# A two-layer sequence kernel: layer-norm statistics of the last shared tiles moved around the low parts, keys and values ahead of x2 on ScalarE, output projection in bf16 pairs

## The chip, the cores and the metric

One Trainium2 chip, one of its cores. The metric is the device time of one execution of the program in microseconds (us), the median of several runs; the profile comes from one execution of its own.

## The reference

4096 tokens (4 sequences of 1024) of width 256 in f32 go through a bucketed linear attention and a mixture of experts, each followed by a residual add and a layer norm.

```python
qkv = x @ W_qkv.T                                   # 16 heads of 16
q = softmax(q, -1) * 16 ** -0.5 ;  k = exp(k)       # buckets of 64 tokens
context = cumsum(k_bucket^T v_bucket), shifted by one bucket
attn = q @ context / max(q . cumsum(sum k), 1e-6)
x = layernorm(x + attn @ W_out.T)
logits = x @ router_w.T + router_b ;  top 2 of 8, gates renormalised
y = ffn_shared(x) + sum over the 2 experts of gate * ffn_e(x)     # 256 -> 1024 -> 256, tanh gelu
out = layernorm(x + y)
```

## The kernel before

**Engines and waits.** Every engine runs a program written by hand, in order; semaphores alone tie them together. Nothing is scheduled by a tool, so the order of the lines in each engine's function is the order in which it works.

**Precision.** Most products take f32 operands as a high and a low bf16 part and add three bf16 products (`terms`: high x high, high x low, low x high). ScalarE (ACT) writes the high part, and VectorE (DVE) or GpSimd (POOL) subtracts it from the f32 value for the low part. The output projection of stage A (L576) is the exception that matters here: it multiplies f32 operands.

**Stage A** (to about 204 us) is a software pipeline over 32 tiles of 128 tokens. In step t TensorE (PE) does the second context product of tile t-1 and the transposes of `eq` (L536) and `attn` (L542), the logits (L547), the projection of q and then of k and v of tile t (L516), the transpose of x2 (L527), the numerators (L566), a context product (L507) and the output projection `WO` of tile t-2 (L576), which the next step's context product (L507) follows. In the same step ScalarE does `eq` = exp(q - max) (L668), `x2` and its high part (L677, L679), exp of the keys and a copy of the values (L686 to L688), a copy of x2T (L652), the high part of one 576 KB piece of the weights (L694), and copies of the transposed eq and attn (L658, L662). VectorE takes the maximum and subtracts it (L777, L780), adds the router's bias (L786), does `shift` (L793, which waits for GpSimd's reciprocal root, L1059), the denominators (L797 to L801), the attention output (L809), the residual add (L817) and its statistics (L819, L822). GpSimd does the reciprocal root (L1059), low parts (L1048, L1053, L1067) and L1070.

**Stage B** is 55 feed-forward tiles of 256 tokens: 11 shared ones, 39 of the experts, and 5 shared ones at the end (the "last shared tiles", j = 0 to 4). A tile is 48 matmuls of L603 into the banks `H` (eight groups of six, one for each `f`), a gelu of each group on ScalarE (L723), after each second one the high part (L711, `high`), VectorE's low part (L949, `low(i, g)`, g = 0 to 3), 48 matmuls of L622 into `Y` (twelve for each g, which wait for `low` of that g), and `outputs`, VectorE's residual add (L967). Two limits on running ahead matter: the gelu of f = 4 waits for `low` of g = 0 and that of f = 6 for `low` of g = 1 (`hf` has two buffers), and the L603 group of f waits for the gelu of f - 4 (four banks).

**The final layer norm** is laid over the last shared tiles. `pairs` lists 16 units m of 256 tokens: five are the `own` results of the last tiles, eleven (`acc`) are loaded from memory. Their turn is: none in tile j = 0, four each in j = 1, 2 and 3 (`own` of tile j-1 first, then three `acc`), three in j = 4, and the last after it. For each m VectorE does two BN_STATS (L993), two BN_AGGR (L996) and a small add of eps (L998, `cve`); GpSimd raises to the power -0.5 (L1135, `crstd`), and one m later normalises the first half (L1139); VectorE makes `cshift` (L1003, `shifts`), which waits for `crstd`; ScalarE normalises the second half (L733). ScalarE's L733 for all m of a tile stand behind that tile's gelus and ahead of the next tile's.

Of the kernel before, what the change touches and what calls it, by code (L numbers as in the profile page):

```python
# [55 lines left out]
REGION = 13424 + 512  # L56
# [25 lines left out]
def build(nc, xT_d, x_d, wqkv_d, wout_d, ffn_d, b1_d, b2_d, rw_d, const_d, out_d):  # L82
    with ExitStack() as ctx:
# [62 lines left out]
        attnT = [carve("A", D) for _ in range(2)]  # L146
        s = [carve("A", D) for _ in range(2)]
        x2T = carve("A", D)
        qmax = carve("A", HEADS)
# [54 lines left out]
        s_ekz, s_shift = sem("s_ekz"), sem("s_shift")  # L204
# [24 lines left out]
        s_last = sem("s_last")  # L229
# [266 lines left out]
        def _(pe):  # L496
# [33 lines left out]
            def step(t, k):  # L530
# [7 lines left out]
                if live(t, 2):  # L538
                    wait(pe, s_attn, t - 1)
                    wait(pe, s_aTe, t - 2)  # L540
# [29 lines left out]
                if live(t, 2):  # L570
                    if isinstance(t, int) and t == 2:
                        pe.wait_ge(s_w0, 48)
                    wait(pe, s_aTe, t - 1)
                    wait(pe, s_res, t - 2)
                    for g in range(KC):
                        mm = pe.matmul(WO[:, 0:D], attnT[k % 2][:, g * P:(g + 1) * P], wout[:, g, :],  # L576
                                       start=(g == 0), stop=(g == KC - 1))
                    mm.then_inc(s_wo, 1)
# [60 lines left out]
        def _(act):  # L639
# [14 lines left out]
            def step(t, k):  # L654
# [4 lines left out]
                if live(t, 2):  # L659
                    wait(act, s_attnT, t - 1)  # L660
                    wait(act, s_wo, t - 3)
                    act.activation(attnT[k % 2], ATT[:, 0:D], ACT.Copy).then_inc(s_aTe, 1)  # L662
                if live(t, -1):
                    split_x(t + 1, (k + 1) % BT if isinstance(t, int) else k + 1)
                if live(t, 0):
                    wait(act, s_qsub, t + 1)
                    wait(act, s_eqT, t - 1)
                    act.activation(eq[k % 2], qs, ACT.Exp).then_inc(s_expq, 1)  # L668
                if not live(t, 0):
# [11 lines left out]
                if live(t, 0):  # L681
                    wait(act, s_kv, t + 1)
                    wait(act, s_ctx, 2 * (t - 1))
                    if isinstance(t, int) and t == 0:
                        act.wait_ge(s_ekz, 1)
                    act.activation(ek[k % 2][0][0:BUCKET], KV[0:BUCKET, 0:D], ACT.Exp).then_inc(s_expk, 1)  # L686
                    act.activation(ek[k % 2][1][BUCKET:P], KV[BUCKET:P, 0:D], ACT.Exp).then_inc(s_expk, 1)
                    act.activation(vx[k % 2][:, :, 0:P], KV[:, D:2 * D].rearrange("p (g n) -> p g n", g=KC),  # L688
                                   ACT.Copy).then_inc(s_vc, 1)
# [62 lines left out]
        def _(dve):  # L752
# [14 lines left out]
            def step(t, k):  # L767
# [20 lines left out]
                if live(t, 3):  # L788
# [4 lines left out]
                    dve.tensor_scalar(shift[o], mv[o][:, 0:1], rstd[o], -1.0, ALU.mult, ALU.mult).then_inc(s_shift, 1)  # L793
                if live(t, 1):
# [189 lines left out]
            def statistics(m):  # L984

                token_tile, src, own = pairs[m]
                if own is None:
                    dve.wait_ge(ld_acc[token_tile], 16)
                for h in range(2):
# [198 lines left out]
```

## Time and profile before

| | us |
|---|---|
| median of 3 runs (lowest, highest) | 807.51 (807.48, 809.8) |
| the profiled execution's own time | 807.86 |
| its span, first to last instruction | 805.7 |
| PE busy in the span | 775.2 (96%) |
| ACT, POOL, DVE busy | 473.1, 414.5, 378.2 |
| PE busy in 100 to 150 us (stage A) | 49.83 |
| PE busy in 760 to 806 us (last shared tiles, end) | 35.18 |

The span is 2.2 us shorter than the execution's own time, which in turn is 0.35 us above the median. A busy share near one says that an engine is the bound of a stretch only if it is not waiting inside its "busy" rows; matmuls are pipelined and their rows overlap by some 0.1 us, so distances between starts are the durations to use.

### The profile page before, as it was taken

Reading aid. Unit: us, or ns where it says so; the run is one execution under the profiler, and the core shown is the slowest. Engines: PE = TensorE matmul, PEld = TensorE weight load, DVE = VectorE, ACT = ScalarE, POOL = GpSimd, SP = SyncE. Lnnn points to the kernel's source line nnn. Section 1 sums busy time; section 2 is a strip of 40 time slices with the busy share of each in tenths; the row PEclk is TensorE's granted clock in tenths of the full one; section 3 lists DMA queues with packets and bytes.
Section 4 is the critical chain, followed back from the end, with each engine's and each line's share of the span. In section 5 each row is a group of like instructions: output and inputs, shape, how many; then the busy total and the mean of one; then the engine's idle time right before and its main releaser. Section 6 shows DMA issues by size and latency. Waiting matters only on the chain.

```text
span 805.7 us, 22979 instructions
## 1 busy us (share of the span) xinstructions
PE 775.2 (96%) x6628; PEld 650.6 (81%) x6629; DVE 378.2 (47%) x1012; ACT 473.1 (59%) x1033; POOL 414.5 (51%) x470
## 2 busy tenths in 40 slices
PE   5999999998799999999999999999999999999986
PEld 3777777776688888888888888888888888888875
DVE  4666666675743333343433433433343343333574
ACT  4788787886355555555555555555555555555564
POOL 2878787887077883133344433333334344433364
PEclk9999999999799999999999999999999999999998
DMA  7777787896389994234444444433444444343853
GB/s 234 232 246 248 229 245 242 263 278 182 106 248 253 272 262 123 58 59 63 65 65 65 65 57 56 63 59 61 64 65 65 65 65 56 57 62 51 234 118 119
DMA packets 141331, 109.20 MB, mean 136 GB/s; under 512 B 76016, under 2 KB 129776, under 8 KB 141296
## 3 DMA queue, kind: packets, MB, share of 16 engines
q1 hardware_dynamic: 126992, 90.08, 42.6%
q0 software_dynamic: 14304, 18.69, 14.3%
q8 instruction: 18, 0.29, 0.2%
q14 instruction: 17, 0.14, 0.1%
HBM read 49.60 MB, written 44.71 MB: 117 GB/s over the span
## 4 chain that ended last, share of the span: by engine, by line
PE 89%; DVE 4%; issue 2%; POOL 2%; ACT 1%; DMA 1%; SPq 0%; DVEq 0%; POOLq 0%; ACTq 0%
PE bank L603 34%; PE bank L622 33%; PE bank L516 8%; PE bank L507 5%; PE bank L576 3%; PE bank L566 2%; PE bank L547 1%; DVE region L993 1%; DVE region L949 1%; PE bank L527 1%; PE bank L536 1%; PE bank L542 1%; DMA const<-in_const 1%; POOL region L1139 1%; ACT region L711 1%
## 5 line engine op out<-in xcount | busy, mean ns | idle before, releaser
L723 ACT ACTIVATE region<-bank,b 128x256 f32<-128x256 f32 x440 | 206.6, 470 | 266.4 <-PE bank L603 222.0
L603 PE MATMUL bank<-region,weights 128*128 128x256 bf16 x2640 | 300.7, 274 | 1.8 <-DVE logits L786 0.3
L622 PE MATMUL bank<-weights,region 128*128 (+1 forms) x2640 | 299.4, 273 | 3.1 <-DVE region L949 3.0
L603 PEld LDWEIGHTS bank<-region,weights 128*128 (+1 forms) x2640 | 256.5, 98 | 39.6 <-issue 6.4
L622 PEld LDWEIGHTS bank<-weights,region 128*128 128x128 bf16 x2640 | 255.3, 98 | 38.3 <-DVE region L949 5.6
L949 DVE TENSOR_TENSOR region<-region 128x512 bf16<-128x512 f32 x220 | 152.9, 695 | 231.4 <-ACT region L711 231.3
L1121 POOL DMA_INDIRECT residual_rows<-region,row_slot x78 | 124.5, 1596 | 158.5 <-DVE region L981 142.5
L711 ACT ACTIVATE region<-region 128x512 bf16<-128x512 f32 x220 | 136.9, 622 | 1.7
L1107 POOL TENSOR_SCALAR row_slot<-mark,const 128x1 int32<-128x1 f32 x78 | 30.3, 395 | 117.3 <-DMA residual_rows<-region,row_slot 103.6
L516 PE MATMUL bank<-region 128*128 128x512 bf16 (+1 forms) x384 | 69.5, 332 | 7.8 <-DMA const<-in_const 7.8
L1053 POOL TENSOR_TENSOR weights<-region,weights 128x1152 f32 (+1 forms) x32 | 75.9, 2373 | 0.0
L1093 POOL DMA_INDIRECT slot_rows_split<-region,slot_i x64 | 66.3, 1035 | 18.1 <-issue 14.9
L977 DVE TENSOR_TENSOR region<-bank,region 128x256 f32<-128x256 f32 x78 | 29.5, 420 | 83.7 <-PE bank L622 83.7
L516 PEld LDWEIGHTS bank<-region 128*128 128x128 bf16 x384 | 38.2, 105 | 25.9 <-DMA const<-in_const 7.5
L507 PE MATMUL bank<-region 128*128 128x136 f32 x256 | 45.7, 301 | 2.0 <-ACT region L688 1.4
L507 PEld LDWEIGHTS bank<-region 128*128 128x128 f32 x256 | 34.0, 189 | 16.4 <-issue 8.6
L694 ACT ACTIVATE weights<-region 128x1152 f32 (+1 forms) x32 | 37.3, 1164 | 2.2 <-DMA region<-in_ffn 2.1
L576 PE MATMUL bank<-region 128*128 128x256 f32 x128 | 33.0, 380 | 0.6 <-ACT region L662 0.6
L668 ACT ACTIVATE region<-region 128x256 f32<-128x256 f32 x32 | 13.3, 417 | 33.2 <-DVE region L780 33.2
L1059 POOL TENSOR_TENSOR region<-region,const 128x1 f32<-128x1 f32 x32 | 17.6, 549 | 27.9 <-DVE region L774 27.9
L1048 POOL TENSOR_TENSOR region<-region 128x256 bf16<-128x256 f32 x32 | 21.4, 670 | 16.0 <-ACT region L644 14.3
L758 DVE TENSOR_TENSOR region<-bank,const 128x272 f32<-128x272 f32 x60 | 26.5, 441 | 4.8 <-PE bank L507 3.7
(103 smaller groups left out, 569.9 us busy)
## 6 DMA issues: line engine op xcount, KB each, us to landing
region<-in_ffn SPq DMA_DIRECT2D x32, 576.0 KB, 4.8
slot_rows_split<-zero SPq DMA_DIRECT2D x39, 258.0 KB, 4.6
region<-token_rows_split SPq DMA_DIRECT2D x16, 512.0 KB, 6.5
region<-residual_rows SPq DMA_DIRECT2D x27, 256.0 KB, 6.9
region<-in_b SPq DMA_DIRECT2D x39, 128.0 KB, 3.2
region<-in_xT SPq DMA_DIRECT2D x16, 256.0 KB, 4.4
region<-in_x SPq DMA_DIRECT2D x32, 128.0 KB, 4.6
token_rows_split<-region SPq DMA_DIRECT2D x32, 128.0 KB, 4.3
```

What stands on the lines that cost most here:

```text
L507: mm = pe.matmul(ctx_ps[:, g, :], ek[k % 2][r][:, g * P:(g + 1) * P], vx[k % 2][:, g, :], start=(k == 0 and r == 0 and g == 0), stop=(k == ...
L516: mm = pe.matmul(out, xs[k % 2][:, xp * KC + c, :], wqkv[wp][:, c, lo:hi], start=(n == 0 and c == 0), stop=(n == len(terms) - 1 and c == K ...
L576: mm = pe.matmul(WO[:, 0:D], attnT[k % 2][:, g * P:(g + 1) * P], wout[:, g, :], start=(g == 0), stop=(g == KC - 1))
L603: mm = pe.matmul(H[f % 4][:, 0:TILE], weights(part * ALL_W + c * FF + f * P, P), XT[p][:, xpart * KC + c, :], start=(m == 0 and c == 0), s ...
L622: mm = pe.matmul(Y[h][:, 0:D], src[:, f, h * P:(h + 1) * P], w2, start=(f == 0 and part == 0 and src is hh), stop=(f == FC - 1 and src is hl))
L694: act.activation(w_part(t, 0), stage[k % 2], ACT.Copy).then_inc(s_wh, 1)
L711: act.activation(hh[:, 2 * g:2 * g + 2].rearrange("p f n -> p (f n)"), hf[g % 2], ACT.Copy)\
L723: act.activation(hf[f // 2 % 2][:, f % 2 * TILE:(f % 2 + 1) * TILE], H[f % 4][:, 0:TILE], ACT.Gelu_apprx_tanh, bias=bias).then_inc(s_g, 1)
L949: dve.tensor_tensor(hl[:, 2 * g:2 * g + 2].rearrange("p f n -> p (f n)"), hf[g % 2], hh[:, 2 * g:2 * g + 2].rearrange("p f n -> p (f n)"), ...
L1053: pool.tensor_tensor(w_part(t, 1), stage[k % 2], w_part(t, 0), ALU.subtract).then_inc(s_wl, 1)
L1093: pool.indirect_dma_start(slot_d, bass.IndirectOffsetOnAxis(ap=slot_i[:, c, k:k + 1], axis=0), sc_f[q][:, t, :], None).then_inc(st_sc[q], 16)
L1121: pool.indirect_dma_start(res_d, bass.IndirectOffsetOnAxis(ap=idx_s[p][:, h:h + 1], axis=0), yo[p][:, h, :], None, compute_op=ALU.add).the ...
```

## The change

It has three parts. In the last shared tiles the two statistics operations of the first m now stand ahead of `low` of g = 0, its aggregates behind it, one statistics operation of the second m behind each of g = 1 and g = 2, and everything else (the second m's aggregates, the third and fourth m, all shifts) behind g = 3; the eps add goes to GpSimd for all m but the last. In stage A ScalarE's three operations on keys and values stand ahead of x2. And the output projection takes attn and the weights as high and low bf16 parts: six bf16 matmuls in place of two f32 ones, a low part of attnT on VectorE behind `shift`, and two operations of GpSimd at the start that split the weights.

```diff
-                    wait(pe, s_aTe, t - 2)
+                    wait(pe, s_aTl, t - 2)
...
+                        pe.wait_ge(s_woh, 2)
-                    wait(pe, s_aTe, t - 1)
+                    wait(pe, s_aTl, t - 1)
                     wait(pe, s_res, t - 2)
-                    for g in range(KC):
-                        mm = pe.matmul(WO[:, 0:D], attnT[k % 2][:, g * P:(g + 1) * P], wout[:, g, :],
-                                       start=(g == 0), stop=(g == KC - 1))
+                    for n, (ap, wp) in enumerate(terms):
+                        for g in range(KC):
+                            mm = pe.matmul(WO[:, 0:D], attnT[k % 2][:, ap, g * P:(g + 1) * P], wout_s[wp][:, g, :],
+                                           start=(n == 0 and g == 0), stop=(n == len(terms) - 1 and g == KC - 1))
...
-                    act.activation(attnT[k % 2], ATT[:, 0:D], ACT.Copy).then_inc(s_aTe, 1)
+                    act.activation(attnT[k % 2][:, 0, :], ATT[:, 0:D], ACT.Copy).then_inc(s_aTe, 1)
...
+                if live(t, 2):
+
+                    wait(dve, s_aTe, t - 1)
+                    dve.tensor_tensor(attnT[k % 2][:, 1, :], ATT[:, 0:D], attnT[k % 2][:, 0, :], ALU.subtract)\
+                        .then_inc(s_aTl, 1)
...
+                if isinstance(t, int) and t == 0:
+                    pool.wait_ge(s_w0, 48)
+                    pool.tensor_copy(wout_s[0], wout).then_inc(s_woh, 1)
+                    pool.wait_ge(s_woh, 1)
+                    pool.tensor_tensor(wout_s[1], wout, wout_s[0], ALU.subtract).then_inc(s_woh, 1)
...
-            def statistics(m):
+            def statistics(m, h):
...
+                wait(dve, s_cmv, 2 * (m - 1) + h + 1)
+                dve.bn_stats(cstats[h], src[:, h, :]).then_inc(s_cst, 1)
+
+            def moments(m):
+
                 for h in range(2):
                     dve.wait_ge(s_cst, 2 * m + h + 1)
                     dve.bn_aggr(cmv[m][:, h, :], cstats[h]).then_inc(s_cmv, 1)
-                dve.wait_ge(s_cmv, 2 * (m + 1))
-                dve.tensor_scalar(cve[m], cmv[m][:, :, 1], EPS, None, ALU.add).then_inc(s_cve, 1)
...
                 for g in range(4):
+                    for part in between.get(g - 0.5, ()):
+                        part()
                     low(i, g)
                     for part in between.get(g, ()):
                         part()
...
+                work = []
+                for m in due:
+                    work += [functools.partial(statistics, m, 0), functools.partial(statistics, m, 1),
+                             functools.partial(moments, m)]
+                    if m > due[0]:
+                        work.append(functools.partial(shifts, m - 1))
+                work += [functools.partial(shifts, m) for m in due[-1:]]
                 tile(TAIL + j, (TAIL + j) % 2, None,
-                     {g: work[len(work) * g // 4:len(work) * (g + 1) // 4] for g in range(4)}, own=j)
+                     {-0.5: work[0:2], 0: work[2:3], 1: work[3:4], 2: work[4:5], 3: work[5:]}, own=j)
...
-                    pool.wait_ge(s_cve, m + 1)
+                    if m + 1 < len(pairs):
+                        pool.wait_ge(s_cmv, 2 * (m + 1))
+                        pool.tensor_scalar(cve[m], cmv[m][:, :, 1], EPS, None, ALU.add).then_inc(s_cve, 1)
+                        pool.wait_ge(s_cve, m + 1)
+                    else:
+                        pool.wait_ge(s_cve_last, 1)
```

VectorE in last shared tile j = 1, from its first low part on, as it stood before (L949 is `low`, L993 statistics, L996 aggregates, L998 the eps add, L1003 `shifts`):

```order
L949 TENSOR_TENSOR region<-region 128x512
L993 BN_STATS region<-region 128x6 x2
L996 BN_AGGR region<-region 128x2 x2
L998 TENSOR_SCALAR region<-region 128x2
L993 BN_STATS region<-region 128x6 x2
L996 BN_AGGR region<-region 128x2 x2
L998 TENSOR_SCALAR region<-region 128x2
L949 TENSOR_TENSOR region<-region 128x512
L1003 SCALAR_TENSOR_TENSOR region<-region 128x2
L993 BN_STATS region<-region 128x6 x2
L996 BN_AGGR region<-region 128x2 x2
L998 TENSOR_SCALAR region<-region 128x2
```

And the same place now (L957 is `low`, L1000 statistics, L1006 aggregates, L1011 `shifts`):

```order
L1000 BN_STATS region<-region 128x6 x2
L957 TENSOR_TENSOR region<-region 128x512
L1006 BN_AGGR region<-region 128x2 x2
L957 TENSOR_TENSOR region<-region 128x512
L1000 BN_STATS region<-region 128x6
L957 TENSOR_TENSOR region<-region 128x512
L1000 BN_STATS region<-region 128x6
L957 TENSOR_TENSOR region<-region 128x512
L1006 BN_AGGR region<-region 128x2 x2
L1011 SCALAR_TENSOR_TENSOR region<-region 128x2
L1000 BN_STATS region<-region 128x6 x2
L1006 BN_AGGR region<-region 128x2 x2
```

All four low parts now stand ahead of the second m's aggregates; before, two m were finished by the second low part and four by the last.

ScalarE in one step of stage A before (L668 is exp of q, L677 and L679 are x2 and its high part, L686 to L688 keys and values, L652 the copy of x2T, L694 the weights):

```order
L668 ACTIVATE region<-region 128x256
L677 ACTIVATE region<-region 128x256
L679 ACTIVATE region<-region 128x256
L686 ACTIVATE region<-bank 64x256
L687 ACTIVATE region<-bank 64x256
L688 ACTIVATE region<-bank 128x2x128
L652 ACTIVATE region<-bank 128x256
L694 ACTIVATE weights<-region 128x1152
```

And now (L677 to L679 are keys and values, L689 and L691 x2 and its high part):

```order
L671 ACTIVATE region<-region 128x256
L677 ACTIVATE region<-bank 64x256
L678 ACTIVATE region<-bank 64x256
L679 ACTIVATE region<-bank 128x2x128
L689 ACTIVATE region<-region 128x256
L691 ACTIVATE region<-region 128x256
L655 ACTIVATE region<-bank 128x256
L697 ACTIVATE weights<-region 128x1152
```

Keys and values move up by two operations, x2 and its high part down by three; nothing else moves.

## Rows read from the trace of the kernel before

**Rows 1.** Engines by stage: stretch, length, then busy us (count) of each, PEclk, DMA

```profile
100.00:150.00 50.00, 49.83 (x364) 36.54 (x363) 33.28 (x121) 40.28 (x96) 42.41 (x45) 1.00 0.80 248
...
214.00:216.00 2.00, 2.00 (x11) 1.44 (x10) 1.45 (x3) 1.36 (x4) 0.00 (x0) 0.50 0.01 2
```

**Rows 2.** PE in order of time, stage A: start, us, line, shapes, count

```profile
148.38 1.03 PE L576 MATMUL bank<-region 128*128 128x256 f32 x4
149.26 0.70 PE L507 MATMUL bank<-region 128*128 128x136 f32 x4
```

**Rows 3.** The chain that ended last, in order of time: start, us, what

```profile
227.03 5.24 PE bank L622 x48
```

**Rows 4.** ACT in order of time, the same step

```profile
146.96 0.58 ACT L677 ACTIVATE region<-region 128x256 f32<-128x256 f32 x1
...
147.94 0.36 ACT L686 ACTIVATE region<-bank 64x256 f32<-64x256 f32 x1
...
148.73 0.38 ACT L688 ACTIVATE region<-bank 128x256 f32<-128x256 f32 x1
```

**Rows 5.** DVE in order of time, stage A, two steps (in brackets idle before, releaser)

```profile
147.94 0.17 DVE L797 COPY region<-bank 128x16 f32<-128x16 f32 x1 [1.14 <-PE bank L566]
...
178.13 0.43 DVE L817 TENSOR_TENSOR region<-bank,region 128x256 f32<-128x256 f32 x1
```

**Rows 6.** POOL in order of time, start of stage A and the step of rows 4

```profile
14.93 0.67 POOL L1048 TENSOR_TENSOR region<-region 128x256 bf16<-128x256 f32 x1 [5.18 <-ACT region L644]
...
149.31 0.68 POOL L1067 TENSOR_TENSOR region<-region 128x256 bf16<-128x256 f32 x1
```

**Rows 7.** DVE in order of time, the last steps of stage A

```profile
197.00 0.21 DVE L793 TENSOR_SCALAR region<-region 128x1 f32<-128x1 f32 x1 [2.08 <-POOL region L1059]
197.13 0.41 DVE L817 TENSOR_TENSOR region<-bank,region 128x256 f32<-128x256 f32 x1
```

**Rows 8.** PE in order of time: first matmuls of last shared tiles j = 1 and 4

```profile
751.04 5.40 PE L603 MATMUL bank<-region,weights 128*128 128x256 bf16 x48
...
786.88 5.40 PE L603 MATMUL bank<-region,weights 128*128 128x256 bf16 x48
```

**Rows 9.** DVE in order of time, around and in the last shared tiles

```profile
748.40 0.69 DVE L949 TENSOR_TENSOR region<-region 128x512 bf16<-128x512 f32 x1 [0.34 <-ACT region L711]
...
768.66 0.89 DVE L949 TENSOR_TENSOR region<-region 128x512 bf16<-128x512 f32 x1
...
774.19 0.16 DVE L1003 SCALAR_TENSOR_TENSOR region<-region 128x2 f32<-128x2 f32 x1 [0.71 <-POOL region L1135]
...
790.07 0.69 DVE L949 TENSOR_TENSOR region<-region 128x512 bf16<-128x512 f32 x1 [2.23 <-ACT region L711]
...
791.34 0.30 DVE L996 BATCH_NORM_AGGREGATE region<-region 128x2 f32<-128x6 f32 x2
...
791.88 0.69 DVE L949 TENSOR_TENSOR region<-region 128x512 bf16<-128x512 f32 x1
...
797.77 0.76 DVE L967 TENSOR_TENSOR region<-bank,region 128x256 f32<-128x256 f32 x2 [0.64 <-PE bank L622]
```

**Rows 10.** POOL in order of time, tile j = 2

```profile
768.46 1.23 POOL L1139 TENSOR_SCALAR region<-region 128x256 f32<-128x256 f32 x1
769.66 0.71 POOL L1135 TENSOR_TENSOR region<-region,const 128x2 f32<-128x2 f32 x1
```

**Rows 11.** ACT in order of time, end of tile j = 2 and start of j = 3

```profile
774.39 0.60 ACT L733 ACTIVATE region<-region 128x256 f32<-128x256 f32 x1 [0.27 <-DVE region L1003]
...
776.96 0.47 ACT L723 ACTIVATE region<-bank,b 128x256 f32<-128x256 f32 x1 [0.18 <-PE bank L603]
777.33 0.62 ACT L711 ACTIVATE region<-region 128x512 bf16<-128x512 f32 x1
```

**Rows 12.** One line's durations in ns, least/median/most, and where it runs

```profile
L1107 POOL TENSOR_SCALAR row_slot<-mark,const x78: 276/285/832, 316.3 to 728.4; 128x1 int32<-128x1 f32 x78
```

**Rows 13.** PE in order of time, behind a pause in the first shared tile

```profile
211.79 0.70 PE L610 MATMUL bank<-region,const 128*128 128x256 f32 x2 [3.44 <-DVE region L888]
```

## What the change should do to the time

> **What bounds the kernel now.** I read the engines by stage first, then the timeline of each engine for one step of stage A and for the last shared tiles, then the chain that ended last. Stage A is TensorE's: it is busy 49.83 of 50 us [rows 1]. In order of time a step of it is a closed row of matmuls, so a matmul that gets shorter shortens the step, until another engine's loop closes it. The middle of stage B is TensorE's too, in pieces of 5.24 us for 48 matmuls [rows 3], two to a tile, and the change does not touch it. In the last shared tiles TensorE waits for low parts on VectorE, which stand behind statistics. From j = 1 to j = 4 three tiles take 786.88 - 751.04 = 35.84 us [rows 8] where 3 x 10.48 = 31.44 would do. So 4.4 us of stalls lie there, and after them VectorE, GpSimd and ScalarE pass small operations to each other.
>
> The sum is made against the profiled execution, 807.86 us, 0.35 above the median of the runs. A difference within 0.3% (2.4 us) is no change that this kernel's measurement can tell.
>
> **The output projection in bf16.** The f32 projection takes 149.26 - 148.38 = 0.88 us of TensorE from its start to the next product's [rows 2]. Its successor is six bf16 matmuls of 256 columns, which cost 5.24 / 48 = 0.109 us each [rows 3], 0.655 together: 0.225 less. For the switch of kind I take 0.015 off and reckon 0.21. Steps t = 2 to 31 are dense, 30 of them: -6.3 us. The lower bound is half of that per step (0.11, -3.3 us), if a loop that is nearly closed takes the rest; the upper is 30 x 0.225 = -6.75.
>
> Why the loops leave room. The context product behind the projection needs the values' copy, and that ended at 148.73 + 0.38 = 149.11 against a product at 149.26 [rows 4, 2]: moved 0.22 forward alone, TensorE would wait some 0.1 us for ScalarE. The reordering gives this back: x2 and its high part held 147.94 - 146.96 = 0.98 us ahead of the keys [rows 4], so the copy now ends near 148.1. The move itself saves nothing and costs nothing while its cover holds: keys, values and their copy took 0.36 to 0.40 each, 1.1 us together, by which x2's high part ends later, near 149.1; GpSimd takes it at 149.31 [rows 6]. If that cover went, GpSimd's low part would be late, then its reciprocal root, then VectorE's `shift`. VectorE's new low part (nearest row: 0.43 us for 256 columns from a bank, [rows 5]) stands in the 1.14 us in which VectorE waited for the numerators [rows 5], and its inputs are older than that. The tight place is the residual add: it started with no idle time ahead of it at 178.13 [rows 5], so VectorE was then no earlier than TensorE. This is why half the gain is the lower bound.
>
> The two splitting operations on GpSimd stand in its idle 5.18 us ahead of 14.93 [rows 6]; by the 0.67 us of a 256-column low part they take some 2 to 3 us. I reckon 0; without the cover it would be those 3 us, once.
>
> In the last steps of stage A TensorE is no longer the bound. The last tile's projection will wait for a low part which stands behind `shift` at 197.00, itself late from GpSimd [rows 7]; before, the residual add followed at 197.13 with its matmul long done. Now there come 0.4 of subtraction and 0.7 of matmul with handoffs. The residual add is then some 1.3 us later, but the reciprocal root which needs its statistics waited for GpSimd anyway until about then. I take +0.3, between 0 and 1.3.
>
> **The last shared tiles.** Statistics no longer stand ahead of the low parts, and low parts alone give TensorE its 10.48 us. But what stood there was also the start of GpSimd's chain. The second m's aggregates now come behind the fourth low part. From there GpSimd has to do three eps adds, three powers and two normalisations until the fourth m's `crstd` is there; VectorE's last `shifts` waits for it, with `outputs` and the next tile's low parts queued behind; ScalarE's last L733 waits for that, and behind it are queued all gelus of the next tile. Without gelu of f = 0 TensorE stops after four groups. That is a ring, and its length is a sum of rows. From the end of the fourth low part:
>
> - aggregates 0.30 and handoff, 0.34 [rows 9]
> - three eps adds of 0.285, 0.86 [rows 12]: the nearest row is the small tensor_scalar of L1107. Bounds: 0.16 each, as VectorE takes for L1003 [rows 9], and the row's worst, 0.83
> - three powers of 0.71, 2.13, and two normalisations of 769.66 - 768.46 = 1.20, 2.40 [rows 10]
> - the last shift 0.16 [rows 9], ScalarE's L733 0.60, three gelus at 777.33 - 776.96 = 0.37 a start, 1.11, and a high part 0.62 [rows 11]
> - the first low part with handoff 0.72; to the second and to the third 791.88 - 790.07 = 1.81 each; to the fourth 0.69 + 0.34 = 1.03 [rows 9]
>
> The sum is 13.59 us for a tile. One thing is added: when GpSimd normalised at 768.46, the low part at 768.66 took 0.89 and not 0.69 us [rows 10, 9]. The new order puts the previous tile's last normalisation against the second low part of the next in the same way, +0.20: 13.8 us. Here the Trainium skill bears (GPSIMD Engine Reference, Specifications): GpSimd shares its SBUF interface with VectorE and contends with its instructions of two SBUF inputs, which a low part is. By that rule the 0.20 stays in the sum; without it the three tiles would cost 0.6 us less.
>
> Tile j = 1 still starts undisturbed at 751.04 on the old clock. Its first low part starts 790.07 - 786.88 = 3.19 later and ends at +3.88, the fourth at +3.88 + 4.65 = +8.53: 759.57 [rows 8, 9]. Three rings later, 800.97, the fourth low part of j = 4 ends. There three m are due, so two eps adds, two powers and one normalisation remain: 0.34 + 0.57 + 1.42 + 1.20 + 0.16 = 3.69, and `outputs` stands at 804.66, against 797.77 [rows 9]. What follows is the same as before. So the end is 6.9 us later, not 4.4 earlier.
>
> **The sum.** 807.86 - 6.3 + 0.3 + 6.9 = 808.76, and on the runs' median 0.35 less: 808.4 us. I say 808.3.
>
> **The rivals.**
>
> *The ring does not bind.* If the shifts and normalisations found room (eps adds near nothing, GpSimd working on while VectorE does low parts), TensorE would gain the 4.4 us: 807.51 - 6.3 + 0.3 - 4.4 = 797.1. For it speaks that GpSimd needs only 4 x (0.285 + 0.71 + 1.20) = 8.8 us a tile, under 10.48 [rows 10, 12]; against it, that its input for three of the four comes after the last low part. 0.1.
>
> *The ring, and TensorE's clock falls in it (the other side).* In the ring TensorE stops between its fourth group and the end of the first gelu. The next tile starts about 1.7 us after the fourth low part (the last two groups of twelve), four groups take 2.62, and the gelu ends 6.5 + 0.5 after it: a pause of 2.6 us in each of three tiles. Behind a pause of 3.44 us [rows 13] the granted clock stood at 0.50, that is 1.2 GHz [rows 1]. If it falls here, four groups take 1.31 instead of 0.655 each. The pause of the next tile has room for a late start, but the last gelus would be late, some 0.6 us a tile: 1.8 us, 810.1; with eps adds at 0.4 instead of 0.285, eleven of them in the chain, 1.3 more: 811.4. It decides from a pause in which the clock does fall; this trace has no fall after a pause as short as 0.7 us. The Trainium skill (TensorE: Matmul & The Clock Gate, Part 1) says that the slow clock is the default and that activity releases it, so it would bring this rival about. 0.27.
>
> *Stage A gains little.* If VectorE's added 0.43 us or the weights' transfer closes the step at its old length, 808.3 + 6.3 = 814.6. Against it 1.14 us of idle time on VectorE [rows 5]. 0.06.
>
> *The stage gains fully and the ring is lighter* (0.225 a step; eps adds of 0.16, eleven: -1.4; no collision: -0.6): 808.3 - 0.45 - 2.0 = 805.9. It belongs to the likeliest case's own range, and a twentieth of the whole lies below 805.1.
>
> **How the numbers follow.** Chances: the forecast with its lighter end 0.57, clock rival 0.27, ring free 0.1, no gain in stage A 0.06. The likeliest case alone ranges from 806 to 810. The range over the cases is 804.8 to 812.0; it leaves out the free ring and the lost gain. Faster by over 0.3% (below 805.1): 0.1 and 0.04 of light ends, 0.14. Slower (above 809.9): most of the clock rival, the lost gain and a little of the forecast, 0.32. Same 0.54.
>
> **What would show it.** Right: a step of stage A 0.2 us shorter, with six rows of L579 in it; in the last shared tiles, no idle time of TensorE ahead of second matmuls in j = 1, then a pause behind the fourth group of j = 2, 3 and 4 of over 2 us with ACT's gelu waiting for VectorE's shift, VectorE's shift waiting for GpSimd's power, and a distance of 13 to 14 us between tiles. Wrong: tiles 10.5 us apart; TensorE waiting for the new low part in stage A; a step of stage A as long as before. The prediction fails most likely by the eps add's price, which no row shows at this shape, and by how much of the 0.21 reaches the step.

## The result, and the profile after

| | before | changed |
|---|---|---|
| median of 7 runs, us | 807.82 (807.48 to 809.8) | 812.59 (810.56 to 814.03) |
| profiled execution, its span | 807.86, 805.7 | 812.86, 810.7 |

The ratio is 1.0048 (95% interval 1.0034 to 1.0061): the change made the kernel slower, by 4.8 us between the two medians and by 3.9 us by the ratio. The forecast was 808.3, "same", with a range up to 812.0. The measured median lies 0.6 us above the range; the ratio, applied to the 807.51 us against which the forecast was made, gives 811.4, inside it. Either is "slower" by the prediction's own bound of 809.9, to which it gave 0.32. The runs of the changed kernel spread over 3.5 us.

The changed kernel's spans can be set against the old ones at four points. First, TensorE in order of time, at the last projection of stage A, the last steps and the first tile of stage B (start, us, line, shapes, count, idle before and its releaser):

```profile
181.14 2.11 PE L517 MATMUL bank<-region 128*128 128x256 bf16 x12
...
187.89 0.72 PE L567 MATMUL bank<-region 128*64 128x144 f32 x8 [1.03 <-ACT region L661]
...
190.61 0.61 PE L548 MATMUL bank<-rw,region 128*128 128x8 f32 x4 [0.26 <-ACT region L655]
194.11 1.46 PE L579 MATMUL bank<-region 128*128 128x256 bf16 x6 [2.88 <-DVE region L800]
195.36 0.63 PE L528 MATMUL bank<-const,region 128*128 128x128 f32 x2
...
202.75 5.49 PE L606 MATMUL bank<-region,weights 128*128 128x256 bf16 x30 [0.26 <-DVE logits L789]
```

The kernel before, at the same two ends:

```profile
185.02 2.11 PE L516 MATMUL bank<-region 128*128 128x256 bf16 x12
...
203.65 4.71 PE L603 MATMUL bank<-region,weights 128*128 128x256 bf16 x30 [0.26 <-DVE logits L786]
```

Up to the last projection 3.9 us were gained. From there to the first tile of stage B it took 21.6 us instead of 18.6, so 3.0 were given back, and 0.9 is left. The largest wait in it is the one of 2.88 us for the new low part L800. The wait of 1.03 us at 187.89 is another matter: ScalarE's copy L661 stood behind a conversion of weights (L697, at 186.40) which had waited 0.68 us for a transfer, and other profiles with the same stage A have 0.24 to 1.18 there. Stage B hands on 1.1: last shared tile j = 1 starts at 749.91 (below), before at 751.04 [rows 8].

One dense step of stage A after the change, and the start of the next, TensorE in order of time:

```profile
138.90 0.72 PE L567 MATMUL bank<-region 128*64 128x144 f32 x8
139.54 0.73 PE L508 MATMUL bank<-region 128*128 128x136 f32 x4
140.11 0.82 PE L579 MATMUL bank<-region 128*128 128x256 bf16 x6
140.81 0.73 PE L508 MATMUL bank<-region 128*128 128x136 f32 x4
...
144.47 0.72 PE L567 MATMUL bank<-region 128*64 128x144 f32 x8
...
145.69 0.82 PE L579 MATMUL bank<-region 128*128 128x256 bf16 x6
146.34 0.71 PE L508 MATMUL bank<-region 128*128 128x136 f32 x4
```

and VectorE and TensorE's weight loads (PEld) beside the first:

```profile
140.31 0.44 DVE L761 TENSOR_TENSOR region<-bank,const 128x272 f32<-128x272 f32 x1
```

```profile
140.81 0.53 PEld L508 LDWEIGHTS bank<-region 128*128 128x128 f32 x4 [0.16 <-DVE region L761]
```

The projection (L579) now holds 140.81 - 140.11 = 0.70 us against 0.88 [rows 2], not the 0.655 of six matmuls: the context product behind it, its weight load included, waits for L761, VectorE's masking of the context sums, which ends at 140.75. In the next step a sequence starts: VectorE sets the masked sums to zero (L759, at 145.98) and does not read the bank with L761. There the projection holds 146.34 - 145.69 = 0.65 us, as long as its six matmuls alone.

The last shared tiles, TensorE in order of time:

```profile
749.91 5.40 PE L606 MATMUL bank<-region,weights 128*128 128x256 bf16 x48
...
760.39 2.78 PE L606 MATMUL bank<-region,weights 128*128 128x256 bf16 x24
765.45 4.09 PE L606 MATMUL bank<-region,weights 128*128 128x256 bf16 x24 [2.28 <-ACT region L726]
769.34 5.81 PE L625 MATMUL bank<-weights,region 128*128 128x256 bf16 x48
...
778.99 2.79 PE L606 MATMUL bank<-region,weights 128*128 128x256 bf16 x24 [1.22 <-ACT region L726]
...
788.22 2.79 PE L606 MATMUL bank<-region,weights 128*128 128x256 bf16 x24 [0.84 <-DMA region<-token_rows_split]
792.53 2.79 PE L606 MATMUL bank<-region,weights 128*128 128x256 bf16 x24 [1.52 <-ACT region L726]
```

Tile j = 1 has no gap. Each later one stops behind its fourth group of six and goes on at 765.45, 778.99 and 792.53, that is 13.54 us apart both times. VectorE in order of time, from the fourth low part of j = 1 to the fourth of j = 2:

```profile
757.75 0.69 DVE L957 TENSOR_TENSOR region<-region 128x512 bf16<-128x512 f32 x1
...
764.24 0.16 DVE L1011 SCALAR_TENSOR_TENSOR region<-region 128x2 f32<-128x2 f32 x1 [2.07 <-POOL region L1162]
...
766.67 0.69 DVE L957 TENSOR_TENSOR region<-region 128x512 bf16<-128x512 f32 x1 [0.91 <-ACT region L714]
...
768.49 0.69 DVE L957 TENSOR_TENSOR region<-region 128x512 bf16<-128x512 f32 x1 [0.96 <-ACT region L714]
...
771.33 0.69 DVE L957 TENSOR_TENSOR region<-region 128x512 bf16<-128x512 f32 x1
```

GpSimd in order of time:

```profile
758.70 0.23 POOL L1158 TENSOR_SCALAR region<-region 128x2 f32<-128x2 f32 x1 [3.59 <-DVE region L1006]
759.01 0.72 POOL L1162 TENSOR_TENSOR region<-region,const 128x2 f32<-128x2 f32 x1
...
763.48 0.72 POOL L1162 TENSOR_TENSOR region<-region,const 128x2 f32<-128x2 f32 x1
...
768.64 1.65 POOL L1166 TENSOR_SCALAR region<-region 128x256 f32<-128x256 f32 x1
```

and ScalarE:

```profile
764.43 0.60 ACT L736 ACTIVATE region<-region 128x256 f32<-128x256 f32 x1 [1.63 <-DVE region L1011]
764.94 1.18 ACT L726 ACTIVATE region<-bank,b 128x256 f32<-128x256 f32 x3
766.01 0.63 ACT L714 ACTIVATE region<-region 128x512 bf16<-128x512 f32 x1
```

That is the ring, row by row: GpSimd idles 3.59 us until the aggregates behind the fourth low part, works through eps, power, normalise to the fourth power at 763.48, VectorE's shift follows at 764.24, ScalarE's normalisation at 764.43, the gelus at 764.94, the high part, and only then the first low part at 766.67.

### The profile page after: what moved, and what is told of

Its sections match the earlier page's. It is cut to its first block, busy times and chain, and to the rows that moved or that the text cites. A ratio compares the mean times of both kernels' runs of the same rounds, so it can differ in the third digit from the quotient of the medians.

```text
span 810.7 us, 23126 instructions
## 1 busy us (share of the span) xinstructions
PE 773.4 (95%) x6677; PEld 651.3 (80%) x6693; DVE 384.7 (47%) x1029; ACT 475.0 (59%) x1033; POOL 426.3 (53%) x487
## 4 chain that ended last, share of the span: by engine, by line
PE 88%; POOL 3%; DVE 3%; ACT 2%; issue 2%; DMA 1%; SPq 0%; POOLq 0%; ACTq 0%; DVEq 0%
PE bank L606 33%; PE bank L625 33%; PE bank L517 8%; PE bank L508 5%; PE bank L567 2%; PE bank L579 2%; DVE region L957 2%; POOL region L1166 1%; PE bank L548 1%; ACT region L714 1%; PE bank L528 1%; POOL region L1162 1%; ACT region L726 1%; PE bank L537 1%; PE bank L543 1%
## 5 line engine op out<-in xcount | busy, mean ns | idle before, releaser
L957 DVE TENSOR_TENSOR region<-region 128x512 bf16<-128x512 f32 x220 | 152.6, 694 | 234.2 <-ACT region L714 234.2
L1115 POOL DMA_INDIRECT slot_rows_split<-region,slot_i x64 | 69.7, 1089 | 18.1 <-issue 14.9
L517 PE MATMUL bank<-region 128*128 128x256 bf16 (+1 forms) x369 | 69.4, 332 | 8.3 <-DMA const<-in_const 7.5
L508 PE MATMUL bank<-region 128*128 128x136 f32 x256 | 47.2, 307 | 1.9 <-ACT region L679 1.4
L508 PEld LDWEIGHTS bank<-region 128*128 128x128 f32 x256 | 34.3, 191 | 14.1 <-issue 9.3
L697 ACT ACTIVATE weights<-region 128x1152 f32 (+1 forms) x32 | 37.0, 1156 | 3.4 <-DMA region<-in_ffn 3.4
L1065 POOL TENSOR_TENSOR region<-region 128x256 bf16<-128x256 f32 x32 | 21.5, 671 | 16.3 <-ACT region L647 14.4
L579 PE MATMUL bank<-region 128*128 128x256 bf16 x192 | 26.8, 277 | 2.9 <-DVE region L800 2.9
L761 DVE TENSOR_TENSOR region<-bank,const 128x272 f32<-128x272 f32 x60 | 26.5, 441 | 5.0 <-PE bank L508 3.9
L1089 POOL TENSOR_TENSOR region<-region 128x256 bf16<-128x256 f32 x32 | 21.6, 676 | 11.5 <-ACT region L691 10.8
```

The costliest lines, as they stand in the source:

```text
L508: mm = pe.matmul(ctx_ps[:, g, :], ek[k % 2][r][:, g * P:(g + 1) * P], vx[k % 2][:, g, :], start=(k == 0 and r == 0 and g == 0), stop=(k == ...
L517: mm = pe.matmul(out, xs[k % 2][:, xp * KC + c, :], wqkv[wp][:, c, lo:hi], start=(n == 0 and c == 0), stop=(n == len(terms) - 1 and c == K ...
L579: mm = pe.matmul(WO[:, 0:D], attnT[k % 2][:, ap, g * P:(g + 1) * P], wout_s[wp][:, g, :], start=(n == 0 and g == 0), stop=(n == len(terms) ...
L697: act.activation(w_part(t, 0), stage[k % 2], ACT.Copy).then_inc(s_wh, 1)
L957: dve.tensor_tensor(hl[:, 2 * g:2 * g + 2].rearrange("p f n -> p (f n)"), hf[g % 2], hh[:, 2 * g:2 * g + 2].rearrange("p f n -> p (f n)"), ...
L1115: pool.indirect_dma_start(slot_d, bass.IndirectOffsetOnAxis(ap=slot_i[:, c, k:k + 1], axis=0), sc_f[q][:, t, :], None).then_inc(st_sc[q], 16)
```

## The experiments

Each ratio is that of the kernel's time to the kernel before on the same chip. Distances in us are between medians. By the ratios a distance comes out up to 0.9 us otherwise, as 3.9 against 4.8 for the change itself.

**The tail alone.** The kernel before with the new `statistics`, `moments`, the slots and GpSimd's eps add; nothing of stage A.

```diff
-                     {g: work[len(work) * g // 4:len(work) * (g + 1) // 4] for g in range(4)}, own=j)
+                     {-0.5: work[0:2], 0: work[2:3], 1: work[3:4], 2: work[4:5], 3: work[5:]}, own=j)
```

(This and the edits below are shown in part.)

> The kernel before with the change of the last shared tiles alone. Theory (the ring through GpSimd, VectorE's last shift and ScalarE's normalisation holds back the next tile's gelus): tiles j = 2, 3, 4 stand 13.5 to 13.6 us apart as in the changed kernel, and the time is 6.1 us above before (813.9), the whole loss of the change and more. Rival (the tail costs what it costs only because stage A delivers it in another state, or the loss is mostly at the end of stage A): under 3 us above before.

Measured: 813.68 us, ratio 1.0066 (1.0045 to 1.0087), 5.8 us above before. The places where TensorE goes on behind its fourth group, in order of time:

```profile
766.12 4.46 PE L603 MATMUL bank<-region,weights 128*128 128x256 bf16 x24 [2.27 <-ACT region L723]
...
779.67 2.79 PE L603 MATMUL bank<-region,weights 128*128 128x256 bf16 x24 [1.20 <-ACT region L723]
...
793.21 4.46 PE L603 MATMUL bank<-region,weights 128*128 128x256 bf16 x24 [2.25 <-ACT region L723]
```

13.55 and 13.54 us apart: the ring is the tail's own and needs nothing of stage A.

**Stage A alone.** The changed kernel with the old tail (the diff above the other way round).

> The changed kernel with the last shared tiles as before: both stage A parts alone. Theory (steps shorter by 0.17 us for 29 steps give 5, the last steps of stage A take 3 back since TensorE waits for the low part of the last attn behind VectorE's shift, and 1 to 1.5 more varies at the start): 1 to 2.5 us below before, 805.5 to 807. Rival (the stage's gain reaches the end in full, and the tail loses more than read from its trace): 5 to 6 us below before.

Measured: 805.57 us, ratio 0.9966 (0.9953 to 0.9979), 2.3 below before, as the theory has it. Its profile takes 200.81 - 180.50 = 20.3 us from the last projection of stage A to stage B, against 21.6 in the changed kernel with the same stage A. The two parts give +5.8 and -2.3; their sum, 3.5, is short of the 4.8 of the whole by 1.3. The intervals, some 1 to 1.7 us to either side, leave that open.

**The low part ahead of the shift.** Stage A alone, VectorE's block of `s_aTl` moved ahead of its wait for `s_rstd`.

```diff
+                if live(t, 2):
+                    wait(dve, s_aTe, t - 1)
+                    dve.tensor_tensor(attnT[k % 2][:, 1, :], ATT[:, 0:D], attnT[k % 2][:, 0, :], ALU.subtract)\
+                        .then_inc(s_aTl, 1)
                 if live(t, 3):
...
                     wait(dve, s_rstd, t - 2)
...
-                if live(t, 2):
-
-                    wait(dve, s_aTe, t - 1)
```

> As the stage A parts alone, but VectorE makes the low part of attnT ahead of its shift (and so ahead of its wait for GpSimd's reciprocal root) instead of behind it. Theory: in the last steps TensorE's projection of the last tile no longer waits for 2.9 us, the chain behind it (transpose of x2, its copy, x2, GpSimd) is free, and the time falls by another 2.5 to 3 us against the stage A parts alone. Rival (TensorE's lower clock and the chain of x2 set the end of stage A whatever the low part does): within 0.7 us of it. In the dense steps no change is expected from either.

Measured: 804.35 us, ratio 0.994 (0.9922 to 0.9957), 1.2 us under stage A alone; between the two expectations. The two intervals overlap, so the time alone is weak; the trace is clearer. TensorE in order of time:

```profile
181.82 2.11 PE L517 MATMUL bank<-region 128*128 128x256 bf16 x12
...
192.35 0.83 PE L579 MATMUL bank<-region 128*128 128x256 bf16 x6 [1.09 <-DVE region L794]
...
200.19 5.63 PE L606 MATMUL bank<-region,weights 128*128 128x256 bf16 x30 [0.26 <-DVE logits L789]
```

The wait fell from 2.88 to 1.09 and the stretch from last projection to stage B from 21.6 in the changed kernel to 200.19 - 181.82 = 18.4, shorter than before's 18.6. Against the 20.3 of stage A alone it is 1.9. What is left of the wait is attn's own high part on ScalarE (L665), which stands behind x2 and its high part.

**ScalarE's order alone.** The kernel before, with keys and values ahead of x2.

```diff
+                if live(t, 0):
+                    wait(act, s_kv, t + 1)
...
                     act.activation(x2s[o][:, 0:D], s[o], ACT.Identity, bias=shift[o], scale=rstd[o])\
                         .then_inc(s_x2h, 1)
-                if live(t, 0):
-                    wait(act, s_kv, t + 1)
```

> The kernel before with ScalarE's keys and values ahead of x2, nothing else. Theory (the f32 projection leaves the values' copy 0.15 us of room, so the order alone frees nothing that TensorE waits for): within 0.7 us of before, 807.9. Rival (the order takes part of the gain of stage A by itself): over 1.5 us below.

Measured: 805.49 us, ratio 0.9961 (0.9948 to 0.9974): 2.6 below before. The theory fell and the rival holds. TensorE, and its weight loads, in order of time:

```profile
141.23 1.03 PE L576 MATMUL bank<-region 128*128 128x256 f32 x4
142.09 0.63 PE L507 MATMUL bank<-region 128*128 128x136 f32 x4
142.55 0.38 PE L536 MATMUL bank<-const,region 128*128 128x128 f32 x2
```

```profile
141.92 0.59 PEld L507 LDWEIGHTS bank<-region 128*128 128x128 f32 x4
```

and the same weight load in the kernel before, in the step of rows 2:

```profile
149.23 0.53 PEld L507 LDWEIGHTS bank<-region 128*128 128x128 f32 x4 [0.22 <-DVE region L756]
```

The context product now takes 142.55 - 142.09 = 0.46 us to its successor, before 0.54 (149.80 - 149.26). Its f32 weights, which are exp of the keys, load while the projection runs, from 141.92, 0.17 ahead of the product. In the kernel before the load starts at 149.23, 0.12 behind the end of the values' copy (149.11) and only 0.03 ahead of the product: in `context` the wait for the copy stands ahead of the load too. I had taken the 0.15 us between that copy and the product for room, and it was the handoff. Steps are 5.64 apart (145.65 - 140.01, the starts of L566) instead of 5.73; over stage A, from the first numerators to the last but one, that is 2.9 us.

**The projection alone.** The changed kernel with ScalarE's old order.

```diff
-                if live(t, 0):
-                    wait(act, s_kv, t + 1)
...
                         .then_inc(s_x2h, 1)
+                if live(t, 0):
+                    wait(act, s_kv, t + 1)
```

> The changed kernel with ScalarE's old order (x2 ahead of keys and values). Theory: the context product behind the projection waits for the values' copy, some 0.05 to 0.15 us in each of 29 steps, so 1.5 to 4 us above the changed kernel (814 to 816.5). Rival (the context product waits for VectorE's L761 as it is, and the copy comes no later than that): within 0.7 us of the changed kernel.

Measured: 817.57 us, ratio 1.0111 (1.0091 to 1.0132), 5.0 above the changed kernel, more than the theory's 1.5 to 4. The steps of stage A are back at 5.73 us, which accounts for it. TensorE in order of time:

```profile
183.34 0.82 PE L579 MATMUL bank<-region 128*128 128x256 bf16 x6
184.22 0.70 PE L508 MATMUL bank<-region 128*128 128x136 f32 x4
```

184.22 - 183.34 = 0.88: six bf16 matmuls take exactly as long as the f32 projection did [rows 2], since the product behind them is not released earlier. So the bf16 projection by itself saves nothing in a step, and the last steps cost 2.4 us here (206.61 - 185.56 = 21.05 against 18.6).

**The tail in another order.** The changed kernel; an m's aggregates now come during the low parts, and the fourth m's shift and its second half move into the next tile.

```diff
+                    slots = {-0.5: (hi(a - 1) if a else []) + st(a) + mo(a), 0: st(b), 1: mo(b) + st(c),
+                             2: mo(c), 3: hi(a) + (st(d) + mo(d) if d else []) + hi(b) + hi(c)}
...
+                    if f == 3 and middle is not None:
+                        normalise_second(middle)
```

(`a` to `d` are the tile's m; `st`, `mo` and `hi` are statistics, moments and shifts.)

> The changed kernel, its tail in another order: aggregates of the first m ahead of the first low part, both statistics of the second m behind it, and so on, so that each m's aggregates come some 1.8 us apart during the low parts and not after the last one; the fourth m's shift stands in the next tile ahead of its first low part, and its normalisation on ScalarE in the middle of the next tile's gelus. Theory (the ring is what costs, since GpSimd's input came after the last low part): no pause behind TensorE's fourth group, tiles 10.5 to 11 us apart, 9 to 10.5 us less than the changed kernel. Rival (GpSimd's work of 8.8 us a tile or ScalarE's added operations hold the tiles at over 12 us whatever the order): less than 4 us gained.

Measured: 802.92 us, ratio 0.9924 (0.9904 to 0.9945), 9.7 us under the changed kernel. TensorE has no gap in any tile, in order of time:

```profile
750.05 5.40 PE L606 MATMUL bank<-region,weights 128*128 128x256 bf16 x48
...
760.53 5.40 PE L606 MATMUL bank<-region,weights 128*128 128x256 bf16 x48
```

The tiles stand 10.48 apart, with the same operations on the same engines. The edit moves three things at once, and the two below take them partly apart. Together, the place of the aggregates, the last shift and the last normalisation, not the amount of work, made the loss.

**Eps adds back on VectorE**, in the order of the changed kernel.

```diff
+                if m + 1 < len(pairs):
+                    dve.wait_ge(s_cmv, 2 * (m + 1))
+                    dve.tensor_scalar(cve[m], cmv[m][:, :, 1], EPS, None, ALU.add).then_inc(s_cve, 1)
...
-                        pool.wait_ge(s_cmv, 2 * (m + 1))
-                        pool.tensor_scalar(cve[m], cmv[m][:, :, 1], EPS, None, ALU.add).then_inc(s_cve, 1)
```

> The changed kernel with the eps add of every m back on VectorE, its place in the order unchanged. Theory (the ring is a sum; in it stand three eps adds of GpSimd at 0.31 us a start, eleven in all, and VectorE's add with its wait puts some 0.1 us in their place only for the first): tiles 12.7 to 12.8 us apart instead of 13.55, and 2.3 to 3 us less than the changed kernel. Rival (ScalarE or VectorE and not GpSimd's chain sets the distance): under 0.7 us less.

Measured: 811.12 us, ratio 1.0033 (1.0022 to 1.0045), 1.5 under the changed kernel; neither expectation. TensorE goes on at 765.70 and 778.83, 13.13 apart: 0.41 a ring and not 0.8. VectorE in order of time shows nearly all of the rest, the fourth m's shift:

```profile
764.13 0.52 DVE L1014 SCALAR_TENSOR_TENSOR region<-region 128x2 f32<-128x2 f32 x1 [1.74 <-POOL region L1163]
```

It took 0.52 us instead of the 0.16 of the changed kernel's, in each of the three rings. Why is open: GpSimd starts a normalisation 0.04 us ahead of it, but does so in the changed kernel too (764.20 against 764.24).

**The last normalisation in the middle of the next tile**, VectorE and GpSimd as in the changed kernel.

```diff
+                    if f == 3 and middle is not None:
+                        normalise_second(middle)
...
-                for m in range(own_at[j - 1], own_at[j]) if j else ():
+                for m in range(own_at[j - 1], own_at[j] - (j < N_FFN - TAIL - 1)) if j else ():
```

> The changed kernel, but ScalarE's normalisation of a tile's last m stands behind the fourth gelu of the next tile instead of ahead of its first. VectorE and GpSimd keep their order. Theory (the ring passes through ScalarE, and beside it runs a second one through VectorE's outputs, statistics and first low part that is 0.8 to 0.9 us shorter): TensorE's pause behind its fourth group is gone and a wait for the first low part stands in its place, tiles 12.6 to 12.8 us apart, 2 to 2.8 us less than the changed kernel. Rival A (ScalarE's queue is the whole loss): tiles 10.5 to 11, over 6 us less. Rival B (it is only GpSimd): no change.

Measured: 809.34 us, ratio 1.0015 (1.0003 to 1.0027), 3.3 under the changed kernel. TensorE in order of time:

```profile
768.69 1.47 PE L625 MATMUL bank<-weights,region 128*128 128x256 bf16 x12 [0.48 <-DVE region L959]
...
781.19 1.47 PE L625 MATMUL bank<-weights,region 128*128 128x256 bf16 x12 [0.42 <-DVE region L959]
...
788.64 5.41 PE L606 MATMUL bank<-region,weights 128*128 128x256 bf16 x48 [1.13 <-DMA region<-token_rows_split]
```

The pause behind the fourth group is gone, a wait for the first low part stands in its place, and the second ring is 781.19 - 768.69 = 12.50 us. The 2 to 2.8 us expected are 3.3 by the medians and 2.7 by the ratios. ScalarE's queue is one of two ways round; the other, through VectorE's residual add and statistics, is only about 1 us shorter. TensorE also waits 1.13 us for a tile's input, as the changed kernel does at 788.22 for 0.84, without a loss there: in the program that load is queued behind the store of the last m.

**Both remedies**, the tail in another order and the low part ahead of the shift:

> The changed kernel with both remedies: the tail in the order of the relief kernel, and VectorE's low part of attnT ahead of its shift. If the two are independent, the 9.7 us of the first and the 1.2 us of the second add: 801 to 802, 6 to 7 us below before. If they are not, it stands where the relief kernel stands, 802.9.

Measured: 799.8 us, ratio 0.9882 (0.9865 to 0.99). That is 8.8 us below before and more than forecast. And with TensorE's transpose of x2 ahead of the projection in the last steps:

```diff
+                if not live(t, 0):
+                    turn_x2(t, k)
                 if live(t, 2):
...
                     mm.then_inc(s_wo, 1)
-                if not live(t, 0):
-                    turn_x2(t, k)
```

> As best, and in the last steps of stage A TensorE transposes x2 ahead of the output projection instead of behind it. Theory (in the changed kernel everything queued on TensorE behind the projection waited with it: x2's transpose, its copy on ScalarE, x2, GpSimd's low part and reciprocal root): another 0.5 to 1.5 us. Rival (the chain of x2 alone sets those steps once the low part is early): within 0.5 us of best.

Measured: 798.6 us, ratio 0.9869 (0.9851 to 0.9887), the fastest of all. From last projection (181.61) to stage B (199.34) it takes 17.7 us, in the kernel above 18.7. The 1.2 us between the two lie within the intervals.

## Why the prediction was right in the tail and wrong in stage A

**The tail: mechanism and size right.** From the start of j = 1 to the `outputs` of j = 4 the kernel before took 797.77 - 751.04 = 46.7 us, the changed one 802.75 - 749.91 = 52.8: +6.1, where the sum had +6.9. The ring from the end of a fourth low part to that of the next first one was reckoned at 13.59 - 4.65 = 8.94 and measured 767.36 - 758.44 = 8.92; the three further low parts 4.65 and 4.66. Tail alone and the other order show that it is the cause.

**The collision: the term was misplaced.** It was to lengthen the second low part by 0.20. The low part at 768.49 took 0.69 as ever, and GpSimd's normalisation at 768.64 took 1.65 instead of 1.23. The Trainium skill's rule (GPSIMD Engine Reference, Specifications) that the two contend agrees with that, but the cost fell on GpSimd at a place where nothing waited for it. Three rings of 0.20 are 0.6 of the 0.8 too much.

**The eps add: sized right.** 0.23 us long, 759.01 - 758.70 = 0.31 from start to start, against 0.285.

**The clock rival: it came and cost nothing.** The clock fell behind the pause of 2.28 us: the next 24 matmuls took 4.09 instead of 2.79 us. In the tail alone it fell behind 2.27 and 2.25. But those rings are as long as the others, 13.54 and 13.55, for the ring goes through ScalarE and VectorE, and TensorE had the time. The 0.6 us a tile had been reckoned for the last gelus; they did not wait. The Trainium skill's statement (TensorE: Matmul & The Clock Gate, Part 1) that the slow clock is the default and activity releases it agrees with the falls; they cost no time here. Nor does one pause decide it: behind 1.22 us the clock stayed, while in the kernel before it fell from 1.00 to 0.50 near 199.5 us, where TensorE's pauses were 0.91 and 0.47 us. The prediction's remark that its trace has no fall after a pause as short as 0.7 us leaves that fall out.

**The range: reached by luck.** The likeliest case ended at 810; the range went to 812.0 for the clock rival, whose price was not paid. That the measured time lies near that rival's 811.4 is luck: what stage A fell short by filled the difference.

**Stage A's steps: the size failed.** 0.21 a step was forecast; steps went from 5.73 to 5.57 in the trace, 0.16. The reason is not the one that I gave. "The move itself saves nothing" is the step of the prediction that failed first: alone it gave 2.6 us, and the projection alone gave a step nothing, where the sum gave it all 6.3. Together they give 0.16, until the context product meets VectorE's L761. That reads the previous context product (L508 at 139.54) from its bank, stands in VectorE's queue behind three operations for the denominators, and has to be done ahead of the product at 140.81. The trace bears this out where L761 is missing: the three steps with L759 in its place take 5.51 to 5.53 us, at least 0.20 less than before's 5.73. No run changes it alone. Over stage A the steps save 5.0 us, 1.3 less than forecast.

**The last steps of stage A: the step that failed most.** They were to cost +0.3, "between 0 and 1.3", and cost 3.0 in the changed kernel's profile and 1.7 in that of stage A alone. The prediction saw that the last projection waits for a low part behind `shift`. It said that the reciprocal root waited for GpSimd until then anyway, and did not ask what is queued behind the projection on TensorE. There x2's transpose (L528) stands, for it ScalarE's copy waits, behind that x2 and its high part, and for those GpSimd's low part and the next root. GpSimd shows the length of that chain, from root to root:

```profile
192.92 0.55 POOL L1076 TENSOR_TENSOR region<-region,const 128x1 f32<-128x1 f32 x1
...
198.77 0.55 POOL L1076 TENSOR_TENSOR region<-region,const 128x1 f32<-128x1 f32 x1
```

These are 5.85 us, in stage A alone 5.25, in the kernel before 3.31 (196.41 to 199.72), and with the low part ahead of the shift 3.31 again: moving the low part takes away the whole of that loss. Of the 1.3 us by which the two profiles of the same stage A differ in the last steps, 0.8 is the wait at 187.89 (1.03 against 0.24) and 0.6 the clock. It had fallen in the window from 194 us, beside what the kernel before shows in the same two microseconds (there it fell at 199.5):

```profile
194.00:196.00 2.00, 1.89 (x8) 1.18 (x8) 0.45 (x2) 0.00 (x0) 0.00 (x0) 0.50 0.12 39
```

```profile
194.00:196.00 2.00, 1.27 (x7) 1.12 (x8) 0.78 (x4) 1.29 (x4) 1.05 (x3) 1.00 0.39 76
```

(columns as in [rows 1]; the first is of the changed kernel). Its last projection took 1.46 us instead of the 0.86 in stage A alone, behind the same wait of 2.88, and the 0.83 in the low-part experiment.

**The start.** The profiled execution lost 1.16 us ahead of the first numerators (17.16 against 16.00). A context product there took 1.24 us against 0.70, and the projection behind it 2.79 against 2.11; the profile shows a granted clock of 1.00 in both. The prediction had 0 for the start. Stage A alone, with the same program there, had 0.70, so the change does not force it. But of nine profiles with the bf16 projection seven show the slow product, and of three without it none, so that the change has a part in it stays open. Between the points above this is why only 3.9 us were gained where the steps gave 5.0.

The sum: -5.0 (steps) + 1.2 (start) + 3.0 (last steps) - 0.3 (router and middle) + 6.1 (tail) = 5.0, the difference of the spans. Forecast were -6.3, 0, +0.3, 0 and +6.9. Steps, start and last steps came out slower than forecast, the tail and the middle a little faster.

## What to carry to other kernels

Spreading small operations between the ones that a bound engine waits for is only half of the question. Ask what chain on other engines those small operations start, how long it is, and which in-order queue its last link blocks; add it up as a ring of rows, and put its first input early. An operand that becomes a weight load should be ready early enough for the load to start ahead of its matmul (0.17 us here), not just ahead of the matmul. And a pipeline's last steps are another program than its dense ones: read the new wait in both.

## What the runs showed of the hardware

An f32 context product took 0.57 us to its successor where its weight load started with it (140.81, changed kernel), 0.54 where the load started 0.03 ahead (kernel before) and 0.46 where it started 0.17 ahead (ScalarE's order alone). For the load in the kernel before the trace names VectorE as the releaser, and the order experiment showed that ScalarE's copy was what counted. GpSimd's normalisation of 256 columns took 1.65 us beside a VectorE low part and 1.23 alone, with the low part unharmed; in the kernel before, it was the low part that took 0.89 and the normalisation 1.23 [rows 9, 10]. Who pays is not fixed: in both it was the one that started later.
